# Second shared unit's down behind the last block, logits turned inside the first gate, and a search with two short operations per count

### Which function is being tuned?

```python
# layer 0, graph: per row of sim (512 values) the 153rd largest is a threshold
sim = einsum('bhnd,bhmd->bnm', Q, K) / (sqrt(d) * H)
threshold = top_k(sim, int(n * 0.3))[0][:, :, -1:]
A = sigmoid(sim) * (sim >= threshold)
A = (A + swapaxes(A, -1, -2)) * 0.5
x = x + tanh(g_xattn[0]) * ((1 - gamma) * layernorm(x) + gamma * A)
# layer 0, mixture: router, the best 2 of 8 experts (hidden 256), one shared expert (hidden 512)
logits = h @ router_w
routed = sum over the best two of w_e * ((silu(h @ w_gate[e]) * (h @ w_up[e])) @ w_down[e])
shared = (silu(h @ sw_gate) * (h @ sw_up)) @ sw_down
x = x + tanh(g_ffn[0]) * (routed + shared)
# layer 1, kv: kv = ctx @ W_k.T + b_k ; out = p @ kv ; sim = out @ kv.T ; softmax(layernorm(sim))
# layer 1: rmsnorm, causal attention, a low-rank modulation mod = 0.1 * tanh(attn @ A)
# whose weights Wv, Wo, A are multiplied together ahead of time, and a gated mlp
```

### Which lines change?

1. The search keeps all its midpoints and steps in three arrays (`mids`, `took`, `tested`). After each count come one operation that chooses the step and one that gives the next midpoint; on VectorE the second of them is issued under the other tile's count. The lower bound is no longer carried along: after the last halving it is selected from the midpoints that were taken and reduced by a maximum.
2. The down product of shared unit 1 (`LATE`) is taken from the place ahead of block 0 and put behind block 14. Its 0.5 MB of weights are loaded again from DRAM at block 12 (`late_down_load`), split during block 14 and behind it.
3. The logits are turned after the third matmul of the first gate, and the ranks are computed after that gate. On VectorE the places are found ahead of the split of unit 1's up.
4. `value_weights` goes from the end of the mixture to the end of the kv phase, into banks 1 and 7; its two copies on ScalarE go ahead of the last exponential and into the attention phase. `wo_a` goes behind the late down, its copy by heads behind the weighted sums.

```diff
 SIM_BANKS = (4, 5, 6, 0)
+WU_BANKS = (1, 7)
+LATE = 1
 HEADS = 16
...
         att = AttentionWeights(sb, sem)
-        g["ml"] = mlp_operands(sb, sem, g)
+        g["ml"], g["small_in"] = mlp_operands(sb, sem, g), att.small_in
...
+def downs_up_to(u):
+    return u if LATE <= u < MLP_FIRST else u + 1
...
     last = max((w for w in range(u) if raw_of(w) == raw_of(u)), default=-1)
-    for done in (g["gate_l"], g["up_l"], g["d_l"]):
+    for done in (g["gate_l"], g["up_l"]):
         at_least(eng, done, last + 1)
+    at_least(eng, g["d_l"], downs_up_to(last))
...
     last = max(w for w in range(MLP_FIRST) if raw_of(w) == p)
-    for done in (g["gate_l"], g["up_l"], g["d_l"]):
+    for done in (g["gate_l"], g["up_l"]):
         eng.wait_ge(done, last + 1)
+    eng.wait_ge(g["d_l"], downs_up_to(last))
...
 def down_lo(dve, g, u):
-    dve.wait_ge(g["d_h"], u + 1)
+    dve.wait_ge(g["d_h"], u if u > LATE else u + 1)
     rest(dve, g, u, DOWN).then_inc(g["d_l"], 1)
...
+def late_down_load(sp, g):
+    slot_done(sp, g, raw_of(LATE))
+    sp.dma_start(g["raw"][raw_of(LATE)][:, DOWN], g["i"]["moe_w"][E_ + LATE][:, DOWN]).then_inc(g["small_in"], 16)
...
+def late_down_hi(act, g):
+    act.wait_ge(g["small_in"], 64)
+    act.activation(g["w_hi"][buffer_of(LATE)][:, DOWN], g["raw"][raw_of(LATE)][:, DOWN], ACT.Copy)       .then_inc(g["kv_centre"], 1)
...
+def late_down_lo(dve, g):
+    dve.wait_ge(g["kv_centre"], 1)
+    rest(dve, g, LATE, DOWN).then_inc(g["d_l"], 1)
...
     low = s_("low", [P, T])
-    mid = s_("mid", [P, T])
-    mid_odd = s_("mid_odd", [P, T])
-    above = s_("above", [P, len(BY_VECTOR)])
-    enough = s_("enough", [P, len(BY_VECTOR)], U32)
+    mids, took, tested = (g["over"]("gr_" + name, [P, T, HALVINGS], F32, "h_lo", 512 + P * k)
+                          for k, name in enumerate(("mids", "took", "tested")))
     cnt = s_("cnt", [P, T])
-    chosen = s_("chosen", [P, T])
     slack = s_("slack", [P, T])
...
                     act.wait_ge(mid_p, len(BY_SCALAR) * (n - 1) + k + 1)
-                act.activation(junk[:, t, :], S[:, t, :], ACT.Sign, bias=mid[:, t:t + 1], scale=-1.0,
+                act.activation(junk[:, t, :], S[:, t, :], ACT.Sign, bias=mids[:, t, n:n + 1], scale=-1.0,
                                accum_out=cnt[:, t:t + 1]).then_inc(cnt_s, 1)
...
             for k, t in enumerate(BY_SCALAR):
-                own = slice(t, t + 1)
                 pool.wait_ge(cnt_s, len(BY_SCALAR) * n + k + 1)
-                step(pool.tensor_scalar(chosen[:, own], cnt[:, own], float(N - 2 * TOP), width[:, n, own], ALU.is_le, ALU.mult))
-                step(pool.tensor_tensor(low[:, own], low[:, own], chosen[:, own], ALU.add))
+                step(pool.tensor_scalar(took[:, t, n:n + 1], cnt[:, t:t + 1], float(N - 2 * TOP), width[:, n, t:t + 1],
+                                        ALU.is_le, ALU.mult))
                 if n + 1 < HALVINGS:
-                    pool.tensor_tensor(mid[:, own], low[:, own], width[:, n + 1, own], ALU.add).then_inc(mid_p, 1)
+                    pool.tensor_scalar(mids[:, t, n + 1:n + 2], took[:, t, n:n + 1], mids[:, t, n:n + 1],
+                                       width[:, n + 1, t:t + 1], ALU.add, ALU.subtract).then_inc(mid_p, 1)
         pool.sem_inc(mid_s, 1)
...
         step(dve.scalar_tensor_tensor(sigma[:], sigma[:], 0.52 * (MEAN_TO_LOW + MEAN_TO_HIGH), slack[:], ALU.mult, ALU.add))
-        step(dve.tensor_tensor(mid[:], low[:], sigma[:], ALU.add))
+        step(dve.tensor_tensor(mids[:, :, 0], low[:], sigma[:], ALU.add))
         dve.sem_inc(mid_v, 1)
...
-        two = slice(BY_VECTOR[0], BY_VECTOR[-1] + 1)
         chain = g["vector_chain"]
-        mids = (mid, mid_odd)
+        step(dve.tensor_copy(tested[:], low[:].unsqueeze(2).broadcast_to([P, T, HALVINGS])))
+        chose, moved = {}, {}
+        def move(t, n):
+            if n + 1 < HALVINGS:
+                dve.wait_ge(chain.sem, chose[t])
+                moved[t] = mark(chain, dve.tensor_scalar(mids[:, t, n + 1:n + 2], took[:, t, n:n + 1], mids[:, t, n:n + 1],
+                                                         width[:, n + 1, t:t + 1], ALU.add, ALU.subtract))
         for n in range(HALVINGS):
-            now, then = mids[n % 2], mids[(n + 1) % 2]
             for t in BY_VECTOR:
-                last = dve.tensor_scalar(junk[:, t, :], S[:, t, :], now[:, t:t + 1], None, ALU.is_ge, ALU.add,
-                                         accum_out=cnt[:, t:t + 1])
-            counted = mark(chain, last)
-            if n > 0:
-                dve.wait_ge(chain.sem, low_moved)
-            if n + 1 < HALVINGS:
-                dve.tensor_tensor(then[:, two], low[:, two], width[:, n + 1, two], ALU.add)
-                dve.tensor_tensor(above[:], now[:, two], width[:, n + 1, two], ALU.add)
-            dve.wait_ge(chain.sem, counted)
-            step(dve.tensor_scalar(enough[:], cnt[:, two], float(TOP) - 0.5, None, ALU.is_ge))
-            if n + 1 < HALVINGS:
-                moved = mark(chain, dve.copy_predicated(then[:, two], enough[:], above[:]))
-            low_moved = mark(chain, dve.copy_predicated(low[:, two], enough[:], now[:, two]))
-            if n + 1 < HALVINGS:
-                dve.wait_ge(chain.sem, moved)
-        dve.wait_ge(chain.sem, low_moved)
+                if n > 0:
+                    dve.wait_ge(chain.sem, moved[t])
+                counted = mark(chain, dve.tensor_scalar(junk[:, t, :], S[:, t, :], mids[:, t, n:n + 1], None, ALU.is_ge,
+                                                        ALU.add, accum_out=cnt[:, t:t + 1]))
+                if t == BY_VECTOR[1]:
+                    move(BY_VECTOR[0], n)
+                elif n > 0:
+                    move(BY_VECTOR[1], n - 1)
+                dve.wait_ge(chain.sem, counted)
+                chose[t] = mark(chain, dve.tensor_scalar(took[:, t, n:n + 1], cnt[:, t:t + 1], float(TOP) - 0.5,
+                                                         width[:, n, t:t + 1], ALU.is_ge, ALU.mult))
+        def highest(pair):
+            own = slice(pair[0], pair[-1] + 1)
+            step(dve.copy_predicated(tested[:, own], took[:, own].bitcast(U32), mids[:, own]))
+            step(dve.reduce_max(low[:, own], tested[:, own], AX))
+        dve.wait_ge(chain.sem, chose[BY_VECTOR[1]])
+        highest(BY_VECTOR)
         for t in BY_VECTOR + BY_SCALAR:
                 dve.wait_ge(mid_s, 1)
+                highest(BY_SCALAR)
             dve.wait_ge(sig_r, t + 1)
...
-    def gate_up_group(self, pe, u, q, between=None):
+    def gate_up_group(self, pe, u, q, within=None, between=None):
...
                                      stop=m == len(passes) - 1 and not more)
+                    if within is not None and which == 0 and m == 2:
+                        within()
             if more:
...
         self.hlo_r.wait(pe, (u + 1) * self.groups)
-        pe.wait_ge(g["d_l"], item + 1)
+        pe.wait_ge(g["d_l"], MLP_FIRST if item == LATE else downs_up_to(item))
         for j in range(len(self.tiles)):
...
         self.h_l.wait(pe, b + 1)
-        pe.wait_ge(g["d_l"], SHARED + b + 1)
+        pe.wait_ge(g["d_l"], downs_up_to(SHARED + b))
...
                 blocks.stage(sp, b + STAGED + 2)
+            if b == BLOCKS - 3:
+                late_down_load(sp, g)
             blocks.store(sp, b)
...
         blocks.place(pool)
-        pool.wait_ge(g["d_h"], 4)
+        pool.wait_ge(g["d_h"], downs_up_to(3))
         for b in range(BLOCKS - 2):
...
         units.hidden_hi_group(act, 0, 0)
-        down_hi(act, g, 1)
         units.silu_group(act, 1)
...
         blocks.rows_hi(act, 1)
-        units.y_ps.wait(act, 2 * T)
         down_hi(act, g, 3)
...
             blocks.hidden_hi(act, b)
+            if b == BLOCKS - 1:
+                late_down_hi(act, g)
             if b + 1 < BLOCKS:
...
         act.activation(g["kv_mean"][:], g["kv_sum"][:], ACT.Copy, scale=-1.0 / N).then_inc(g["kv_centre"], 1)
-        act.wait_ge(g["kv_centre"], 1)
+        act.wait_ge(g["kv_centre"], 2)
         act.activation(g["kvT"][:], g["kvT"][:], ACT.Identity, bias=g["kv_mean"][:, 0:1]).then_inc(g["kv_centre"], 1)
...
         act.activation(g["kv_warm"][:], tg[:, 0:1], ACT.Exp)
-        att.value_weights_hi(act, 0, bank[:, 6:8, :])
...
-        units.gate_up_group(pe, 0, 0, logits_turned)
-        routing.ranks(pe, bank[:, 6, :])
+        units.gate_up_group(pe, 0, 0, logits_turned, lambda: routing.ranks(pe, bank[:, 6, :]))
         units.gate_up_group(pe, 0, 1)
...
         blocks.turn_rows(pe, 1)
-        units.down(pe, 1)
         blocks.gate_up(pe, 0)
-        units.acc_r.wait(pe, 2 * T)
+        units.acc_r.wait(pe, T)
         for b in range(BLOCKS):
...
-        att.wo_a(pe, bank[:, 4, 0:P])
         blocks.y_r.wait(pe, BLOCKS)
-        att.value_weights(pe, bank[:, 6:8, :])
+        units.down(pe, 1)
+        att.wo_a(pe, bank[:, 2, 0:P])
...
         routing.choose(dve, step, eids_f, at_f)
```

(34 more changed lines are left out.)

### Where does the old version spend its time?

How to read it: one execution, slowest core, us unless ns; L and a number is a source line. 1 busy time by engine, 2 the same in 40 slices (tenths; PEclk the granted TensorE clock), 3 DMA queues, 4 the chain that set the end, 5 groups by cost and what they waited for, 6 DMA issues and landing times.

```text
span 419.5 us, 5297 instructions; the slowest of 8 cores (405.8 to 419.5 us)
## 1 busy us (share of the span) xinstructions
PE 307.4 (73%) x1686; PEld 260.2 (62%) x1686; DVE 295.6 (70%) x642; ACT 227.3 (54%) x408; POOL 157.8 (38%) x316
## 2 busy tenths in 40 slices
PE   3500005599998884998676963898698789999996
PEld 1200005368886763777556732697698789999995
DVE  0799998846699994788545768354678864866654
ACT  2789994545647652556466576531167554535520
POOL 4377770526201551143106676803057220522400
PEclk9955556589999999799896595699859887999999
DMA  5799400342699999379863470639820074462001
GB/s 138 262 340 287 151 1 0 150 152 107 204 296 297 272 346 306 102 245 316 285 208 102 138 287 1 219 64 213 179 40 2 2 285 167 152 219 83 2 0 50
DMA packets 18651, 69.93 MB, mean 167 GB/s; under 512 B 3914, under 2 KB 4362, under 8 KB 14730
## 3 DMA queue, kind: packets, MB, share of 16 engines
q1 hardware_dynamic: 15984, 52.07, 40.0%
q0 software_dynamic: 2640, 17.53, 12.6%
HBM read 54.35 MB, written 10.49 MB: 155 GB/s over the span
## 4 chain that ended last, share of the span: by engine, by line
PE 52%; DVE 21%; DMA 11%; ACT 5%; SPq 5%; issue 4%; POOL 1%; ACTq 0%; POOLq 0%; DVEq 0%
PE bank L648 17%; DVE gr_junk L569 8%; PE bank L678 8%; DMA outputs_by_expert<-bl_out 5%; PE bank L969 5%; SPq L1756 5%; PE bank L1016 3%; PE bank L1886 3%; DMA unit_raw<-in_moe_w,ro_weights_at 3%; PE bank L1980 3%; DVE unit_lo L278 2%; PE bank L1965 2%; PE bank L453 1%; DMA ctxT<-in_ctxT 1%; PE bank L439 1%
## 5 line engine op out<-in xcount | busy, mean ns | idle before, releaser
L278 DVE TENSOR_TENSOR unit_lo<-unit_raw,unit_hi 128x1024 fp32r<-128x1024 f32 x65 | 87.0, 1376 | 10.4 <-ACT unit_hi L269 5.3
L269 ACT ACTIVATE unit_hi<-unit_raw 128x1024 fp32r<-128x1024 f32 x50 | 50.1, 1055 | 7.1 <-DMA unit_raw<-in_moe_w,ro_weights_at 7.1
L278 POOL TENSOR_TENSOR unit_lo<-unit_raw,unit_hi 128x1024 fp32r<-128x1024 f32 x10 | 24.7, 2470 | 59.1 <-ACT unit_hi L269 59.1
L453 PE MATMUL bank<-ident,gr_sim 128*128 128x128 f32 x32 | 6.1, 378 | 47.4 <-DVE gr_sim L591 47.4
L1035 POOL CAST unit_hi<-unit_raw 128x1024 fp32r<-128x1024 f32 x13 | 15.9, 1221 | 62.8 <-PE bank L1016 40.6
L648 PE MATMUL bank<-ml_xT_hi,unit_hi 128*128 128x256 f32 x128 | 37.2, 290 | 0.0
L482 ACT ACTIVATE gr_junk<-gr_sim,gr_mid 128x512 bf16<-128x512 f32 x48 | 34.6, 723 | 3.9 <-POOL gr_mid L524 1.2
L648 PE MATMUL bank<-ml_xT_lo,unit_hi 128*128 128x256 f32 x128 | 36.7, 287 | 0.0
L648 PE MATMUL bank<-ml_xT_hi,unit_lo 128*128 128x256 f32 x128 | 36.7, 286 | 0.0
L453 PEld LDWEIGHTS bank<-ident,gr_sim 128*128 128x128 f32 x32 | 5.9, 290 | 47.6 <-issue 47.6
L1016 PE MATMUL bank<-unit_hi,bl_hT_hi 128*128 128x512 f32 x30 | 14.4, 479 | 19.2 <-DVE bl_hT_lo L1003 19.2
(11 more groups left out here) (339 smaller groups left out, 989.0 us busy)
## 6 DMA issues: line engine op xcount, KB each, us to landing
unit_raw<-in_moe_w SPq DMA_DIRECT2D x10, 1536.0 KB, 11.7
unit_raw<-in_mlp_w SPq DMA_DIRECT2D x8, 1536.0 KB, 7.1
rows_by_expert<-bl_kept SPq DMA_DIRECT2D x1, 3840.0 KB, 29.2
bl_kept<-rows_by_expert SPq DMA_DIRECT2D x15, 256.0 KB, 7.4
outputs_by_expert<-bl_out SPq DMA_DIRECT2D x15, 256.0 KB, 4.4
at_K<-h_hi SPq DMA_DIRECT2D x8, 256.0 KB, 4.2
unit_hi<-in_values POOLq DMA_DIRECT2D x1, 1056.0 KB, 6.6
unit_lo<-in_values POOLq DMA_DIRECT2D x1, 1056.0 KB, 9.1
```

What stands on the lines that cost most here:

```text
L269: act.activation(g["w_hi"][buffer_of(u)][:, part], raw[:, part], ACT.Copy).then_inc(ready, 1)
L278: return eng.tensor_tensor(g["w_lo"][buffer_of(u)][:, part], g["raw"][raw_of(u)][:, part], g["w_hi"][buffer_of(u)][:, part].bitcast(F32), ...
L453: last = pe.matmul(bank[:, t, q * P:(q + 1) * P], S[:, q, t * P:(t + 1) * P], ident[:], start=True, stop=True)
```

### What were the times without the change?

| what | value |
|---|---|
| time, median of 3 (lowest to highest) | 423.95 us (422.97 to 425.63) |
| the profiled execution: its time, its span | 421.45 us, 419.5 us |
| spans of the 8 cores | 405.8 to 419.5 us |
| granted TensorE clock, mean of a core | 0.841 to 0.853 |
| busy: PE, DVE, ACT, POOL | 73%, 70%, 54%, 38% |
| chain that ended last: PE, DVE, DMA | 52%, 21%, 11% |
| DMA moved | 69.93 MB |

### Faster or slower?

Slower: a run takes 1.3% more time than it did.

The changed kernel took 429.67 us, the median of six executions (427.85 to 430.39), against 424.79 us for the kernel before on the same chip (six executions, 421.93 to 426.27). The ratio is 1.0126, with a 95% interval of 1.0069 to 1.0183, so the change made the kernel slower by about 1.3%. A ratio is formed from undisturbed executions alone, so that it isn't exactly the quotient of the medians. Timed again on another chip, the same kernel gave 1.0091 (1.0054 to 1.0129), so the loss there is 3.8 us.

A forecast was written before the change was run, and what follows sets the result against it. The kernel was taken as bound by one engine after another, the change acting on four stretches: -2.2 - 2 - 0.8 + 0.6 = -4.4 us from 423.95, taken as -5.2: 418.8 us, range 413 to 423.5.

The forecast's parts named there:

- the search: VectorE's 24 halvings: 1.76 us each in place of 1.88, 2.9 us less; with about 0.7 us given back, net -2.2 us.
- the late down: Second shared unit's down (5.47 us of TensorE) taken from ahead of block 0: -2 us, earlier start of the loads included.
- the wait at the ranks: Logits turned earlier may stall TensorE under 1 us at the ranks: counted as +0.3 us.
- The last 0.8 us of the forecast: From -4.4 to -5.2 us, for a little more of the down's 5.47 us kept on cores with less DMA waiting.
- the estimate of 0.21 us from one count to the next: On VectorE, each count was to take 0.67 + 0.21 us, from 0.20 us seen between a short operation's start and the count.
- the 0.7 us that the prediction allowed: Filling the history, the selection and the maximum, around VectorE's halvings, give back about 0.7 us.
- the move of their matmuls: Value weights' matmuls no longer hold TensorE before the first normalised tile: -0.8 us; last exponential and third tile's transposes delayed: +0.3 us.
- stores behind loads in the blocks: After a block's output copy the path waits 18.95 us for a store behind weight loads, so the down's 5.47 us isn't counted in full.
- behind the last block: There the down's 5.5 us fall into the wait for store and gather and GpSimd's issue of gathers: 0.

### Why was the prediction wrong?

The prediction was 418.8 us, 1.2% faster; the kernel became 1.3% slower. The largest term that failed is that of the search, counted as a gain and measured as a loss; the late down gave nothing that the time shows, the wait at the ranks, counted as 0.3 us, cost 1.4 us or more, and the placing of keys and queries (SyncE's DMAs within SBUF ahead of the attention's scores), which the prediction didn't mention, cost 0.8 to 2.2 us. The last 0.8 us of the forecast, from -4.4 to -5.2 us for cores with less DMA waiting, were added without a row behind them.

**Main cause: the new search costs time.** The prediction counted the search as 2.2 us less. The mixture's first transpose came 2.7 us later (78.1 against 75.4), the largest loss of any stretch, and with the new search alone in the kernel before the whole took 1.0039 of its time (1.0007 to 1.0071), 1.6 us of a loss of 3.8 to 5.4 us. In the changed kernel, the old search put back brought the ratio from 1.0126 to 0.9959 (on different chips, intervals of half a per cent each way; against the changed kernel's 1.0091 on a third chip it is 1.3%). The step that failed is the estimate of 0.21 us from one count to the next. It came from a selection that takes 0.16 us, behind which a count started 0.20 us later. The new operation reads two of its values as per-partition scalars and takes 0.27 us; the count needs it and starts 0.31 us behind its start, 0.04 us behind its end, as it did before behind the selection. (The count also stands in VectorE's queue behind the operation that chooses the step, 0.12 us after its start; no run separates the two.) 0.67 + 0.31 is 0.98 us for a count, and 0.976 was measured, against 0.94 before: 24 halvings of 1.952 us in place of 1.878 are 1.8 us more, and filling the array, the selection and the maximum add the rest, about the 0.7 us that the prediction allowed. Before, five short operations behind two counts took 0.54 us of a halving; now two stand behind each count, four in all, and take 0.31 us each time, 0.62 us. The other two tiles weren't the limit: on core 1 ScalarE's last count ended at 61.0 us, VectorE's at 66.0.

**Second: the ranks.** The prediction allowed 0.3 us for TensorE waiting at the ranks. It waited 1.4 to 2.1 us on all eight cores, and from the first gate to the first down the median core took 25.0 and 26.2 us in two executions, against 23.6. In the slower of the two TensorE also ran at the lower clock behind that wait: on core 1 the granted clock was 0.66 from 93 to 97 us, and 1.00 in the other execution. The shown cause is a hold between two engines: a VectorE subtraction with two SBUF operands took 1.4 to 2.1 us in place of 0.17 and ended with GpSimd's 2.4 us split on every core. With that split made to wait for the choice, the subtraction took 0.17 us and the stretch 23.6; the time of the whole, 1.0061 (0.9999 to 1.0123), doesn't separate it from the changed kernel. Before, the routing came a little later and missed the split. The Trainium skill, "SBUF — State Buffer", section "Who interferes with whom", says that a VectorE instruction with two SBUF inputs contends with a GpSimd instruction that reads SBUF, and that the order of issue decides which of two blocks. The traces agree: the subtraction, begun second, took 2.07 us here, and another such operation 1.51 us once the split was moved.

**Third: the value weights.** The prediction gave the move of their matmuls -0.8 us and +0.3 us, and looked at TensorE and the last exponential. The first tile did gain: on core 2, from its normalisation to the copy of its transpose, 2.08 us passed in place of 2.54. But the stretch to the attention's first transpose grew from 23.3 to 24.0 us (23.6 with the new search alone, so not all of it need come from here), and a part that the prediction never mentioned lost more. ScalarE's second copy, now in the attention phase, held GpSimd's split, and the 2.1 MB load that GpSimd asks for behind it ran into the placing of keys and queries: 12.8 and 14.2 us in place of 12.0, up to 18.0 on single cores. With the load asked for ahead of the split the stretch was 12.0 us again, on every core; the ratio was 1.0037 (0.9995 to 1.0079) in place of 1.0091 (1.0054 to 1.0129). Over all executions 23 of 40 cores with a late load took more than 12.5 us, and none of 40 with an early one.

**Fourth: the late down.** The prediction counted taking the second shared unit's down from ahead of block 0 as 2 us less. That its 5.47 us would not come back whole was right, but the reason given, stores behind loads in the blocks, was not the first to act. Ahead of block 0 only 2.1 to 2.5 us were saved, since VectorE had to add the first unit's products and split weights in that time; the down had filled the wait. TensorE, idle for 2.8 us, then ran part of block 0's gate at 1.2 GHz on five and six of the eight cores (granted clock 0.57 over 4 us on core 1), and the median core lost 1.6 us. Net -0.5 to -0.8 us before the first block's down, and behind the last block, where the prediction had 0, it cost 0.4 to 1.6 us: +1.1 and -0.4 us in the two executions. The loss of clock isn't certain: with the search of before put back, TensorE waited the same 2.84 us on every core and ran the gate at full clock on all eight, so that 2.3 us were kept ahead of the first block's down and about 2 in all. With the down put back the ratio was 1.0121 (1.0054 to 1.0187), so the time shows no gain from this step; an interval of 3 us each way can't exclude the predicted 2.

**What adds up.** In a second execution of the changed kernel the stretches differed from those before by these, each the median of eight cores: search +2.7, ranks +1.4, late down -2.5 +1.7 ahead and +0.4 behind, kv +0.7, placing +0.8: +5.2 us. The blocks were 3.1 us shorter (84.4 against 87.5), which leaves +2.1. The ratio of that kernel says +3.8 us (0.91% of 420), between the two: the time is that of the slowest core and a median of executions, the stretches are medians of the cores of one.

**What stays open.** The blocks themselves (block 0's down to the last down) took 80.3 to 88.8 us in ten executions of nine kernels, more than any effect here, so it isn't settled how much of a delay ahead of them the DMA-bound part gives back. Nor is it why putting back the old search gave 1.3 to 1.7% inside the changed kernel while the new one alone cost 0.4%. The full clock in block 0's gate would be 1.4 us of it in the one execution that was profiled, but with three parts undone together, the search among them, the gate took 8.5 us again; no run separates this from chance. The single parts are known by mechanism and stretch, not to a microsecond in the whole. That the new search, the early split and the late copies together cost 1.5% is measured: without them the kernel stood at 0.9939 (0.9887 to 0.9992), with them at 1.0091 on the same chip. Which part of the remaining change gains is not known. The 0.5 MB that is loaded again was never taken out by itself.

### What carries over to other kernels?

- The cost of a chain of small operations is set by the durations of those on the chain, not by their number. Take the duration from an operation with the same kinds of operands: two per-partition scalars cost 0.27 us where immediates cost 0.16.
- Before an instruction is moved earlier, look at what the neighbouring engine does at the new time; before one is moved later, follow everything that waits for it, up to the DMAs that are issued behind it.
- Work that is taken out ahead of a wait saves only what the wait doesn't take back, here 2.1 to 2.5 of 5.5 us: ask what else fills the gap and what ends last there. TensorE, idle for 2.8 us, came back at half clock in some executions and not in others.

### What did the runs show of the hardware that was not expected?

- On VectorE a `tensor_scalar` on 128x1 took 0.20 us with one per-partition scalar and 0.27 with two; one with immediates on 128x2 took 0.16. On GpSimd the form with two took 0.38 us, against 0.19 for a `tensor_tensor` of the same size, so that two operations there took 0.3 + 0.38 where three had taken 0.29 + 0.19 + 0.19.
- A VectorE subtraction on 128x4 can show 2.07 us in a trace, in place of 0.17: its time includes the hold by GpSimd, and no wait is listed for it. A VectorE operation that reads one operand from PSUM was not held during the same split.
- A 1 MB load that overlapped placings of 256 KB landed in 15.9 us in place of 8.5, and the placings in 7.0 in place of 4.0, on core 1 in one execution.
- The same wait of TensorE, 2.84 us ahead of block 0's gate, was followed by 1.2 GHz on core 1 in one execution (11 matmuls in 4 us) and by 2.4 GHz on all eight cores in another (21 in 4 us on core 1).
